# Two attentions and two expert mixtures on eight cores: the second attention's products divided by key tiles, its normalisation moved to ScalarE, all expert sums on TensorE

## The chip, the cores and the metric

One Trainium2 chip, 8 cores, the same program on each with its own data. The metric is device time in microseconds of the slowest core, median of several executions.

## The reference

16 sequences of 512 tokens by 128 features, float32, two per core. LN is a layer normalisation without weights.

```python
n = LN(x);  x = x + n + attention_a(n)        # 16 heads of 64, causal softmax, q/k/v/out without bias
x = x + moe(LN(x))                            # the same weights both times
x = x + attention_b(LN(x))                    # 16 heads of 8
x = x + moe(LN(x))

# attention_b, per head:
scores = (q @ k.T) * 8 ** -0.5 * exp(-alpha * abs(i - j))     # decay by distance, not causal
out    = (softmax(scores) @ v) joined over heads @ Wo.T + bo
# moe: 8 experts, 128 -> 128, the 2 likeliest per token
gate = softmax(x @ Wg + bg);  w = top-2 of gate, divided by their sum, 0 elsewhere
y    = sum over e of w[e] * (We[e] @ x + be[e])
```

## The kernel before

Each core has two sequences, called lanes (l = 0, 1). A tile is 128 tokens, so a lane has four. Every engine runs one program in a written order: the function `run` walks through slots, and in each slot calls, for lane 0 and then for lane 1, what that engine does there. Lane 1 is 4 slots behind (`OFFSET`). A lane's slots are: units of attention a (68), `tail_a` (first mixture, 24), `head_b` (12), units of attention b (68), `tail_b` (second mixture, 24). Engines wait for each other by semaphores only; an instruction that waits holds up all that stands behind it on its engine.

**Attention b.** A unit is one head and one tile of queries, 64 units per lane. In slot n, TensorE computes the scores of unit n (L1355: 64 rows, 512 columns, into one of three banks shared by both lanes) and turns unit n - 3 (L1370: eight transposes of 64 x 64). VectorE, one slot on, multiplies scores by the decay and takes the maximum (L1008); GpSimd subtracts from the maximum (L482); ScalarE, behind the turning, takes the exponential (L658) into one of `PT_SLOTS_B` = 5 slots of probabilities. A score waits until VectorE has freed its bank.

Eight units are a group (4 heads, half of the queries). `values_by_probs_b` (L1308, products at L1322) multiplies a group's probabilities by the values: 4 key tiles x 4 heads, 128 rows and 32 columns of the array each, all in one go in the slot with m % 8 = 1, where m = n - 3. It writes to one bank that both lanes share, so it waits for the other lane's copy (ScalarE, `keep_group`, L645, m % 8 = 3) or, every second time, for the other lane's quad to be normalised (VectorE, `normalise_quad`, L987 and L990). After two groups TensorE turns the quad of four heads (`turn_quad`, L1330, m % 16 = 4). As the lanes are four slots apart, a product of one lane or the other comes every fourth slot.

**In front of it.** In `tail_a`, tiles 0 and 1 of the mixture are scaled and summed by VectorE (`mix`, L891), tiles 2 and 3 are scaled by ScalarE (L698) and summed by TensorE with identity weights (`sum_scaled`, L1143). TensorE turns the gates (L1150), ScalarE copies them (L705), and TensorE multiplies them by the biases (`expert_biases`, L1157). `finish_mix` (L904) adds it all up on VectorE. Expert product 7 of a lane waits until product 4 has left its bank. Then `head_b`: statistics on VectorE (L791 to L809), deviation on GpSimd (L433), normalisation on VectorE (L815), transposes (L1111), projections, splits of queries and keys (L971, L973), 8 DMAs per quad that stack them (L274; some of the first quad's are ScalarE's), and then scores. TensorE runs `CLOCK_TURNS` = 24 idle transposes (L1190) ahead of the first scores and `HEAD_TURNS` = 16 ahead of lane 1's heads (L1410) at the end of attention b.

**The last mixture** is the same code, but GpSimd sums tile 2 of both lanes (`sum_tile`, L447 to L459: additions of 512, 256 and 128 columns, then the residual) and TensorE only tile 3. Stores follow `finish_mix`.

## Time and profile before

| | |
|---|---|
| median of 3 runs | 392.34 us (392.33 to 393.12) |
| the profiled execution | 392.2 us |
| its span, slowest core (4) | 390.4 us; the others 387.9 to 390.1 |
| busy: TensorE, ScalarE, VectorE, GpSimd | 340.7, 259.6, 247.0, 182.7 us |
| attention b, products of the two lanes | 257.8 to 357.5 us |
| last mixture | from about 360 us |

The span runs from the first to the last instruction of a core; the time of an execution has some 1.8 us more around it. In timelines a row is a start, a length, engine, line, operation and the count of instructions that it merges; the brackets say how long the engine had been idle and what released it. PE is TensorE, PEld its weight load, DVE VectorE, ACT ScalarE, POOL GpSimd, SP the engine that issues most DMAs. One float32 matmul is two records at L1322 and one at L1355 and L1370.

### The profile page before, as it was taken

To read this page: it belongs to the slowest core of one execution; us is meant where nothing else is said; L and a number is where in the kernel's file an instruction comes from. 1 tells how busy PE (TensorE), PEld (TensorE's weight loads), DVE (VectorE), ACT (ScalarE), POOL (GpSimd) and SP (SyncE) were. 2 spreads that over 40 slices of the span, in tenths; PEclk is the share of its full clock that TensorE was granted. 3 is DMA by queue.
4 is the path that set the end of the run, shared out by engine and by line. 5 is a ranking of instruction groups with operands and counts; after the bars stand their busy time and mean duration, and the time that the engine had idled before them with its cause. 6 is when DMAs were issued, how large, how long until landed. Compare 5 with 4: busy or idle time off the path is not lost.

```text
span 390.4 us, 10701 instructions; the slowest of 8 cores (387.9 to 390.4 us)
## 1 busy us (share of the span) xinstructions
PE 340.7 (87%) x3708; PEld 251.1 (64%) x3708; DVE 247.0 (63%) x1001; ACT 259.6 (66%) x700; POOL 182.7 (47%) x293
## 2 busy tenths in 40 slices
PE   0587898899889998899899987899999999998993
PEld 0355665666557665665698875666667666766782
DVE  1676655554555455552047795887878878755797
ACT  1349898999999999996203931476767667572382
POOL 2515333433444444444411040898788878772133
PEclk9999899999999999998999999699999999999999
DMA  6830000000000000000000004615114000000001
GB/s 173 234 42 3 0 3 3 1 2 2 3 1 2 3 3 2 2 0 3 2 0 2 0 3 75 121 26 84 26 30 82 6 2 4 2 2 2 1 3 54
DMA packets 11365, 9.78 MB, mean 25 GB/s; under 512 B 2704, under 2 KB 8752, under 8 KB 11312
## 3 DMA queue, kind: packets, MB, share of 16 engines
q1 hardware_dynamic: 9680, 7.86, 10.0%
q10 hardware_dynamic: 1632, 1.25, 1.5%
q8 instruction: 30, 0.49, 0.5%
q14 instruction: 23, 0.19, 0.2%
HBM read 4.38 MB, written 0.52 MB: 13 GB/s over the span
## 4 chain that ended last, share of the span: by engine, by line
PE 65%; DVE 12%; issue 11%; ACT 5%; DMA 4%; POOL 2%; SPq 1%; DVEq 0%; ACTq 0%; POOLq 0%
PE R L1370 9%; PE O L1322 8%; PE O L1218 7%; PE R L1246 7%; PE R L1265 5%; PE O L1103 5%; PE R L1355 5%; PE O L1104 3%; DMA heads_a<-in 3%; PE O L1105 3%; DVE tokens L891 3%; PE R L1304 3%; PE O L1355 2%; ACT units L618 2%; DVE units L931 2%
## 5 line engine op out<-in xcount | busy, mean ns | idle before, releaser
L473 POOL TENSOR_SCALAR units<-units,inverse_sum 128x128 f32<-128x128 f32 (+3 forms) x128 | 66.4, 532 | 98.7 <-DVE inverse_sum L920 98.5
L482 POOL TENSOR_SCALAR units<-units,max_b 128x512 f32<-128x512 f32 x128 | 86.6, 694 | 29.4 <-DVE max_b L1008 29.2
L931 DVE CUSTOM_DVE_ANT_0 units<-R,causal 128x128 f32<-128x128 f32 (+3 forms) x128 | 57.9, 485 | 62.7 <-issue 30.0
L658 ACT ACTIVATE probs_t<-R 128x512 f32<-128x512 f32 x128 | 68.6, 614 | 41.2 <-PE R L1370 40.8
L618 ACT ACTIVATE units<-units,neg_max 128x128 f32<-128x128 f32 (+3 forms) x128 | 72.6, 574 | 5.5 <-DVE neg_max L931 5.5
L1008 DVE CUSTOM_DVE_ANT_0 units<-R,decay 128x512 f32<-128x512 f32 x86 | 56.5, 686 | 14.4 <-issue 11.6
L1370 PE MATMUL R<-ident,units 64*128 64x64 f32 x1024 | 56.2, 230 | 1.4 <-POOL units L482 0.8
L605 ACT ACTIVATE probs_t<-R 128x128 f32<-128x128 f32 (+3 forms) x128 | 49.4, 444 | 6.2 <-PE R L1265 5.9
L1370 PEld LDWEIGHTS R<-ident,units 64*128 64x128 f32 x1024 | 48.7, 142 | 5.5 <-issue 2.1
L1246 PE MATMUL R<-parts 64*128 64x384 f32 (+3 forms) x384 | 48.9, 349 | 0.6 <-ACT probs_t L605 0.5
L1265 PE MATMUL R<-ident,units 64*128 64x64 f32 x640 | 34.2, 229 | 14.0 <-DVE neg_max L931 10.2
L1265 PEld LDWEIGHTS R<-ident,units 64*128 64x128 f32 x640 | 28.9, 141 | 23.0 <-issue 15.0
L1355 PE MATMUL R<-parts 64*128 64x512 f32 x86 | 40.5, 503 | 2.6 <-DMA parts<-heads_a 0.7
L1218 PE MATMUL O<-probs_t,tokens 128*64 128x512 f32 (+3 forms) x256 | 39.3, 450 | 1.5 <-issue 1.5
L1246 PEld LDWEIGHTS R<-parts 64*128 64x128 f32 x384 | 31.2, 189 | 11.2 <-issue 7.5
L1008 DVE CUSTOM_DVE_ANT_0 units<-O,decay 128x512 f32<-128x512 f32 x42 | 28.8, 686 | 8.6 <-issue 8.6
L1322 PE MATMUL O<-probs_t,heads_a 128*32 128x256 f32 x512 | 31.0, 382 | 1.1 <-DVE tokens L990 1.1
L1218 PEld LDWEIGHTS O<-probs_t,tokens 128*64 128x64 f32 x256 | 18.1, 140 | 20.7 <-issue 17.0
L618 ACT ACTIVATION_READ_ACCUMULATOR units<-units,neg_max 128x1 f32 x128 | 27.0, 211 | 0.0
L433 POOL TENSOR_TENSOR rstd<-var_eps,minus_half 128x4 f32<-128x4 f32 x8 | 8.3, 1040 | 38.7 <-DVE var_eps L809 38.7
L1355 PEld LDWEIGHTS R<-parts 64*128 64x128 f32 x86 | 16.4, 198 | 12.3 <-DVE max_b L1008 7.4
L1322 PEld LDWEIGHTS O<-probs_t,heads_a 128*32 128x32 f32 x512 | 16.0, 109 | 12.1 <-issue 3.4
(146 smaller groups left out, 589.1 us busy)
## 6 DMA issues: line engine op xcount, KB each, us to landing
parts<-heads_a SPq DMA_DIRECT2D x58, 64.0 KB, 2.4
heads_a<-in SPq DMA_DIRECT2D x2, 512.0 KB, 10.8
tokens<-in SPq DMA_DIRECT2D x2, 256.0 KB, 6.0
probs_t<-in ACTq DMA_DIRECT2D x2, 256.0 KB, 6.8
probs_t<-in SPq DMA_DIRECT2D x2, 256.0 KB, 9.5
wo_sb<-in SPq DMA_DIRECT2D x1, 512.0 KB, 13.4
out<-tokens SPq DMA_DIRECT2D x4, 128.0 KB, 1.9
decay<-in SPq DMA_DIRECT2D x1, 448.0 KB, 6.8
```

Source lines behind the costliest of these rows:

```text
L473: nc.gpsimd.tensor_scalar(probs_a[l][:, m % P_SLOTS[A], 0:cols], probs_a[l][:, m % P_SLOTS[A], 0:cols], inverse_sum[l][:, m:m + 1], 1.0, A ...
L482: nc.gpsimd.tensor_scalar(logits_b[l][:, m % P_SLOTS[B], :], logits_b[l][:, m % P_SLOTS[B], :], -1.0, max_b[l][:, m:m + 1], ALU.mult, ALU. ...
L618: nc.scalar.activation(probs_a[l][:, e % P_SLOTS[A], 0:cols], probs_a[l][:, e % P_SLOTS[A], 0:cols], ACT.Exp, scale=-1.0, bias=neg_max[l][ ...
L658: nc.scalar.activation(probs_tb[l][:, t // 2 % PT_SLOTS_B, :, P * (i % 2):P * (i % 2) + P].rearrange("p j (a c) -> p a j c", a=2), turned_ ...
L931: nc.vector.tensor_tensor_reduce(out=probs_a[l][:, n % P_SLOTS[A], 0:cols], in0=scores_bank(l, n)[:, 0:cols], in1=causal[:, SEQ - cols:SEQ ...
L1008: nc.vector.tensor_tensor_reduce(out=logits_b[l][:, e % P_SLOTS[B], :], in0=single_bank(l, e), in1=decay[:, first:first + SEQ], scale=1.0, ...
L1218: mm = nc.tensor.matmul(O[l][DK * hh:DK * hh + DK, P * j:SEQ], v_a[l][:, j, DK * (h % V_HEADS):DK * (h % V_HEADS) + DK], probs_t[l][:, h % ...
L1246: mm = nc.tensor.matmul(scores_bank(l, n)[:, 0:cols], q[rows, slot, queries], k[rows, slot, 0:cols], start=(which == 0), stop=(which == 2))
L1265: mm = nc.tensor.transpose(to[:, half, HALF_P * j:HALF_P * j + HALF_P], of[rows, P * j:P * j + P], ident[rows, rows])
L1322: mm = nc.tensor.matmul(shared_bank[ROW * hh:ROW * hh + ROW, HALF * half:HALF * half + HALF], v_b[l][:, j, QUAD * g + hh:QUAD * g + hh + 2 ...
L1355: nc.tensor.matmul(single_bank(l, n), q_stack[l][rows, g, P * i:P * i + P], k_pad[l][rows, 2 * (g % 2) + hh // 2, :], start=True, stop=Tru ...
L1370: mm = nc.tensor.transpose(to[:, half, HALF_P * j:HALF_P * j + HALF_P], of[rows, P * j:P * j + P], ident[rows, rows])
```

## The change

- `values_by_probs_b` takes a key tile j. Tiles 0 to 2 are issued where the whole product was, tile 3 one slot later (`GROUP_AT`); only each lane's last group is issued in one go. `PT_SLOTS_B` goes from 5 to 6, and two helpers' buffers move for it.
- The normalisation ahead of attention b is ScalarE's: VectorE computes `shift` = -mean / deviation, ScalarE four activations per lane. Lane 0's statistics follow directly on its `finish_mix`; GpSimd computes the deviation before it pads the values; TensorE's transposes of lane 0's input come a slot sooner.
- GpSimd's `sum_tile` is gone; TensorE sums tiles 2 and 3 in both mixtures, and `finish_mix` has two operations instead of three. In the first mixture ScalarE copies the turned gates before it scales in the same slot, and TensorE does the biases a slot sooner.
- `HEAD_TURNS` goes from 16 to 8.

```diff
-PT_SLOTS_B = 5
+PT_SLOTS_B = 6
-POOL_TILE = MIX_TILES
-POOL_SUMS = [[False, False], [True, True]]
-POOL_STEPS = 4
-HEAD_TURNS = 16
-GROUP_AT, KEEP_AT, TURN_AT, NORMALISE_AT = 1, 3, 4, 5
-NORMALISE_B_AT = [1, 3]
+HEAD_TURNS = 8
+GROUP_AT = [1,1,1,2]
+KEEP_AT, TURN_AT, NORMALISE_AT = 3, 4, 5
+TURN_INPUT_AT = [3, 4]
+NORMALISED_BY_ACT = [(B, 0)]
+NORMALISE_B_AT = [0, 3]
...
+        shift = sbs("shift", [P, TILES])
-        qk_f = [t[:, TB:TB + 2 * SEQ].rearrange("p (a q) -> p a q", a=2) for t in arena]
-        heads_b_t, raw_b = [t[:, 0, :] for t in qk_f], [t[:, 1, :] for t in qk_f]
+        qk_f = [t[:, TB - 2 * SEQ:TB].rearrange("p (a q) -> p a q", a=2) for t in arena]
+        heads_b_t, raw_b = [t[:, 0, :] for t in qk_f], [t[:, 7, :] for t in heads_a]
...
 GpSimd; sum_tile and its calls are removed:
             def head_b(l, k):
                 if k == 0:
+                    inverse_deviation(l, B, 0)
+                if k == 1:
                     pad_values(l)
-                if k == 1:
-                    inverse_deviation(l, B, 0)
...
 ScalarE:
+            def normalise(l, stage, j, src):
+                if (stage, j) in NORMALISED_BY_ACT:
+                    act.wait_ge(shift_ready[l], NORMALISED_BY_ACT.index((stage, j)) + 1)
+                    for i in range(TILES):
+                        nc.scalar.activation(normed[l][:, i, :], src[:, i, :], ACT.Identity, bias=shift[l][:, i:i + 1],
+                                             scale=rstd[l][:, i:i + 1]).then_inc(normed_ready[l], 1)
 in mixture:
+                if k == SCALE_AT[stage] and stage == A:
+                    transposed_gates(l, stage)
                 if 0 <= k - SCALE_AT[stage] < SCALED_PRODUCTS:
                     scale_product(l, stage, MIXED_PRODUCTS + k - SCALE_AT[stage])
-                if k == SCALE_AT[stage] + 1:
+                if k == SCALE_AT[stage] + 1 and stage == B:
                     transposed_gates(l, stage)
 in head_b:
+                if k == [2, 3][l]:
+                    normalise(l, B, 0, stream[l])
...
 VectorE, in normalise:
                 dve.wait_ge(rstd_ready[l], nth(stage, 2, j + 1))
+                if (stage, j) in NORMALISED_BY_ACT:
+                    nc.vector.scalar_tensor_tensor(out=shift[l][:, :], in0=mean_var[l][:, :, 0], scalar=-1.0, in1=rstd[l][:, :],
+                                                   op0=ALU.mult, op1=ALU.mult).then_inc(shift_ready[l], 1)
+                    return
 in finish_mix:
-                dve.wait_ge(summed[l], summed_until(l, stage))
+                dve.wait_ge(summed[l], nth(stage, SCALED_PRODUCTS, SCALED_PRODUCTS))
+                for src, tiles in ((stream, slice(0, MIX_TILES)), (resid, slice(MIX_TILES, TILES))):
 in tail_a (removed from head_b, k == 0):
+                if k == TAIL_SLOTS[A] - 1:
+                    dve.wait_ge(mixed[l], 2)
+                    deviations(l, B, 0, stream[l])
...
 TensorE:
-            def values_by_probs_b(l, r):
+            def values_by_probs_b(l, r, j):
 (its waits now under "if j == 0", its loop over j gone, pvb_done raised with j == TILES - 1)
-                    if m % GROUP == GROUP_AT and m > GROUP:
-                        values_by_probs_b(l, m // GROUP - 1)
+            def products_b(l, n):
+                m = n - LAG[B]
+                for j, at in enumerate(GROUP_AT):
+                    r, place = divmod(m - GROUP - at, GROUP)
+                    if place == 0 and 0 <= r < GROUPS - 1:
+                        values_by_probs_b(l, r, j)
 in mixture:
-                if k == SCALE_AT[stage] + 2:
+                if k == SCALE_AT[stage] + 1 + stage:
                     expert_biases(l, stage)
-                if MIXED_PRODUCTS + k - SCALE_AT[stage] - 2 in summed_products(stage, l):
+                if 0 <= k - SCALE_AT[stage] - 2 < SCALED_PRODUCTS:
                     sum_scaled(l, stage, MIXED_PRODUCTS + k - SCALE_AT[stage] - 2)
 in head_b:
-                if k == 4:
+                if k == TURN_INPUT_AT[l]:
                     transpose_input(l, B, 0)
```

## Rows read from the trace of the kernel before

**Rows 1.** The page: busy time of each engine, share of the span, instructions.
```profile
PE 340.7 (87%) x3708; PEld 251.1 (64%) x3708; DVE 247.0 (63%) x1001; ACT 259.6 (66%) x700; POOL 182.7 (47%) x293
```

**Rows 2.** Windows by period: stretch, length, busy time of the engines, clock, DMA.
```profile
270.50:277.24 6.74, 6.63 (x110) 4.62 (x109) 5.32 (x21) 4.33 (x9) 5.80 (x9) 1.00 0.49 80
277.24:284.41 7.17, 6.66 (x109) 4.68 (x109) 6.23 (x24) 4.80 (x10) 5.85 (x10) 1.00 0.00 0
...
290.76:297.10 6.34, 6.20 (x106) 4.27 (x105) 4.97 (x17) 4.41 (x10) 5.39 (x9) 1.00 0.45 77
```

**Rows 3.** Chain of waits, 290.5 to 297.3: shares by line.
```profile
by line: PE O L1322 34.4%; PE R L1370 30.2%; PE R L1355 23.7%; PE O L1355 7.1%; issue 6.4%; DVE max_b L1008 0.7%; DVEq L296 0.5%
```

**Rows 4.** Timeline, TensorE, 290.5 to 297.3: start, us, engine, line, operation.
```profile
290.76 1.93 PE L1322 MATMUL O<-probs_t,heads_a 128*32 128x256 f32 x32
292.63 0.49 PE L1355 MATMUL R<-parts 64*128 64x512 f32 x1
...
293.31 0.47 PE L1355 MATMUL R<-parts 64*128 64x512 f32 x1
...
293.43 0.47 PE L1355 MATMUL O<-parts 64*128 64x512 f32 x1
...
295.93 0.50 PE L1355 MATMUL R<-parts 64*128 64x512 f32 x1
...
297.10 0.42 PE L1322 MATMUL O<-probs_t,heads_a 128*32 128x256 f32 x4
```

**Rows 5.** Timeline, TensorE, 270.4 to 284.6.
```profile
275.16 0.48 PE L1355 MATMUL O<-parts 64*128 64x512 f32 x1
...
275.56 0.66 PE L1330 MATMUL O<-ident,probs_t 128*128 128x128 f32 x4
276.15 0.50 PE L1355 MATMUL R<-parts 64*128 64x512 f32 x1
...
284.41 0.42 PE L1322 MATMUL O<-probs_t,heads_a 128*32 128x256 f32 x4 [0.37 <-DVE tokens L990]
```

**Rows 6.** Timeline, VectorE, 290.5 to 297.3.
```profile
293.30 0.69 DVE L1008 CUSTOM_DVE_ANT_0 units<-R,decay 128x512 f32<-128x512 f32 x1 [1.37 <-issue]
```

**Rows 7.** Timeline, 218 to 262: first mixture to first scores.
```profile
219.03 4.31 ACT L698 ACTIVATE heads_a<-R,gates 128x128 f32<-128x128 f32 x16
...
219.37 0.68 PE L1157 MATMUL O<-be_sb,gates_t 128*128 128x128 f32 x4
...
223.94 0.48 PE L1103 MATMUL R<-we_hi,parts 128*128 128x512 f32 x1
...
224.72 0.61 PE L1157 MATMUL O<-be_sb,gates_t 128*128 128x128 f32 x4
...
239.69 2.78 PE L1190 MATMUL R<-ident 128*128 128x128 f32 x24
...
243.16 0.46 PE L1355 MATMUL R<-parts 64*128 64x512 f32 x1 [0.69 <-DMA parts<-heads_a]
```

**Rows 8.** Windows, 230 to 280: the clock stands before the DMA share.
```profile
240.00:260.00 20.00, 17.75 (x210) 13.33 (x209) 15.64 (x48) 8.81 (x16) 14.30 (x22) 0.83 0.54 95
```

**Rows 9.** Timeline, 350 to 391: end of the second attention.
```profile
358.46 1.91 PE L1190 MATMUL R<-ident 128*128 128x128 f32 x16
...
358.95 0.48 DVE L990 TENSOR_TENSOR tokens<-O,inverse_b 128x32 f32<-128x32 f32 x4
```

**Rows 10.** Timeline, 370 to 391: last mixture.
```profile
374.18 1.13 DVE L891 SCALAR_TENSOR_TENSOR tokens<-heads_a,gates,tokens 128x128 f32<-128x128 f32 x4
...
376.82 3.00 POOL L455 TENSOR_TENSOR heads_a<-heads_a 128x512 f32<-128x512 f32 x3 [10.45 <-ACT heads_a L698]
...
377.05 0.91 PE L1157 MATMUL O<-be_sb,gates_t 128*128 128x128 f32 x6
...
378.35 2.15 DVE L891 SCALAR_TENSOR_TENSOR tokens<-heads_a,gates,tokens 128x128 f32<-128x128 f32 x4
...
387.01 0.62 DVE L904 TENSOR_TENSOR tokens<-tokens,O 128x256 f32<-128x256 f32 x2
```

More of the change, by code:

```diff
@@ L103 @@
 LANE_SLOTS = TAIL_B_AT + TAIL_SLOTS[B]
-def summed_products(stage, l):
-    return [n for n in range(MIXED_PRODUCTS, len(PRODUCTS)) if not (POOL_SUMS[stage][l] and PRODUCTS[n][0] == POOL_TILE)]
 def unit_a(n):
@@ L284, in nth @@
             return stage * per + k
-        def summed_until(l, stage):
-            return sum(len(summed_products(s, l)) for s in range(stage + 1))
-        def pool_steps(l, stage, k):
-            return POOL_STEPS * sum(POOL_SUMS[s][l] for s in range(stage)) + k
         def hold(eng, passed):
@@ L523, in tail_b @@
                     inverse_deviation(l, B, 1)
-                if k == SCALE_AT[B] + 2 and POOL_SUMS[B][l]:
-                    sum_tile(l, B)
             def round_weights(raw, hi):
@@ L707, in mixture @@
             def mixture(l, stage, k):
+                if k == NORM_AT[stage] + 2:
+                    normalise(l, stage, 1, resid[l])
                 if k == NORM_AT[stage] + 4:
@@ L1155, in expert_biases @@
                 pe.wait_ge(gt_ready[l], nth(stage, 1, 1))
-                for i in range(POOL_TILE + POOL_SUMS[stage][l]):
+                for i in range(MIX_TILES):
                     nc.tensor.matmul(O[l][:, P * i:P * i + P], gates_t[l][:, :], be_sb[:, i, :], start=True, stop=True)
@@ L1306, in project_a @@
                 mm.then_inc(woa_done[l], 1)
-            def values_by_probs_b(l, r):
-                pe.wait_ge(ptb_ready[l], GROUP * (r + 1))
+            def values_by_probs_b(l, r, j):
                 g, half = r // 2, r % 2
-                if r % 2 == l:
-                    if l == 0 and r == 0:
-                        pe.wait_ge(vb_ready[1], 1)
-                    else:
-                        pe.wait_ge(hb_ready[1 - l], (r + l) // 2)
-                else:
-                    pe.wait_ge(ob_ready[1 - l], r + l)
-                for j in range(TILES):
-                    for hh in range(QUAD):
-                        mm = nc.tensor.matmul(shared_bank[ROW * hh:ROW * hh + ROW, HALF * half:HALF * half + HALF], v_b[l][:, j, QUAD * g + hh:QUAD * g + hh + 2, :].rearrange("p h c -> p (h c)"),
-                                              probs_tb[l][:, (QUAD * r + HEAD_ORDER.index(hh)) % PT_SLOTS_B, j, :], start=(j == 0), stop=(j == TILES - 1))
-                mm.then_inc(pvb_done[l], 1)
+                if j == 0:
+                    pe.wait_ge(ptb_ready[l], GROUP * (r + 1))
+                    if r % 2 == l:
+                        if l == 0 and r == 0:
+                            pe.wait_ge(vb_ready[1], 1)
+                        else:
+                            pe.wait_ge(hb_ready[1 - l], (r + l) // 2)
+                    else:
+                        pe.wait_ge(ob_ready[1 - l], r + l)
+                for hh in range(QUAD):
+                    mm = nc.tensor.matmul(shared_bank[ROW * hh:ROW * hh + ROW, HALF * half:HALF * half + HALF], v_b[l][:, j, QUAD * g + hh:QUAD * g + hh + 2, :].rearrange("p h c -> p (h c)"),
+                                          probs_tb[l][:, (QUAD * r + HEAD_ORDER.index(hh)) % PT_SLOTS_B, j, :], start=(j == 0), stop=(j == TILES - 1))
+                if j == TILES - 1:
+                    mm.then_inc(pvb_done[l], 1)
             def turn_quad(l, g):
@@ L1391, in step_b @@
                 turn_lanes_b({l: n}, n + OFFSET * l)
-                rest_b(l, n)
+                products_b(l, n)
+                quads_b(l, n)
             def both_b(n):
@@ L1466, in tail_b @@
                 if k == 0:
-                    values_by_probs_b(l, GROUPS - 1)
+                    for j in range(TILES):
+                        values_by_probs_b(l, GROUPS - 1, j)
                 if k == 2:
```

40 lines of the change are left out of this document (9 added, 31 removed).

## The prediction, made before the change was run

> **What bounds the kernel now.** I read the page first: TensorE is busy 87% of the span, ScalarE 66%, VectorE 63% [rows 1]. A busy share is an average, so I went on by stages, to those that the change touches: the second attention, the stretch in front of it, the last mixture.
>
> In the second attention both lanes advance in slots of two units, and every fourth slot ends in one product of probabilities with values (16 matmuls, 32 records). Three kinds of period stand there: 6.34 us plain, 6.74 us where a quad is turned in it, 7.17 us where the product waits for VectorE's quad [rows 2]. Fourteen products (7 groups in each of two lanes) are followed by more units of their lane, and these the change divides; the last group of each lane stays whole.
>
> The chain of waits through a plain period has TensorE on nearly all of it [rows 3], but TensorE alone would be quicker. Behind a product the scores start at 292.63, 293.31 and 293.43 [rows 4]: a slot costs 0.80 us, 0.68 to its second score and 0.12 on to the next slot's first. In the last slot it is 0.68 to the second score, 0.40 from there to the product (as from the second score at 275.16 to the next operation on 128 rows at 275.56 [rows 5]), and from product to score 292.63 - 290.76 = 1.87. That is 3 x 0.80 + 0.68 + 0.40 + 1.87 = 5.35 of 6.34. In the other 1.0 TensorE waits for VectorE to free a bank of scores: the score at 295.93 starts 3.30 after the first, where three slots are 2.40. VectorE needs 8 x 0.61 = 4.9 us a period (a row of 0.69, of which 0.08 overlaps the read of its accumulator) and sits idle 1.37 behind the product [rows 6], as only three banks of scores lie ahead of it. So a plain period is VectorE's 4.9 us and the hole that a product tears into its supply.
>
> **The division of the products.** The first three key tiles (24 records) keep their place, the fourth (8 records) comes a slot later. Records start in sets of four: one set lasts 0.42, so the other seven follow at (1.93 - 0.42) / 7 = 0.215 [rows 4]. The first part then takes 1.87 - 2 x 0.215 = 1.44 to the next score, the small one 0.215 + 0.42 - 0.06 = 0.58 (0.06 as between 1.93 and 1.87). The small part also makes a 0.12 passage between two scores one of 0.40 to another shape. TensorE pays 0.40 - 0.12 + 0.58 - 0.43 = 0.43 per division.
>
> Plain period, from the first score behind the first part (time 0): VectorE starts at 293.30 - 292.63 = 0.67 and has two units until 0.67 + 2 x 0.61 + 0.04 = 1.93. The second score is at 0.68, the small part at 1.08, the next score at 1.66, VectorE's third unit at 2.33. A hole of 0.40 opens. VectorE runs on from there without one, so the score that waited for it at 3.30 waits until 3.70. The product is shorter by 0.43. The period moves by -0.03, eight times: -0.2.
> Period with a turned quad: TensorE is the limit from the third slot on, whose score waited only 0.1 there. The quad costs 0.40 + 0.59 - 0.12 [rows 5]. All starts shift by 0.42 and 0.43 comes back: 0, three times.
> Third kind: it ends with VectorE's quad, then the product [rows 5]. The long hole is shorter by 0.43, the new one is 0.40: -0.03, three times, -0.1. Together -0.3.
> Bounds: below, the 0.40 hole never opens, VectorE having a score in hand: -0.40 each, -5.6. Above, TensorE becomes the limit all through: +0.43 each, +6.0. I stay in the middle, since TensorE has 1.0 in hand in eight of fourteen periods, and VectorE no further score at 1.93.
>
> The 0.40 passage is what the trace shows between scores (64 rows) and operations on 128 rows; scores among themselves pass in 0.12 [rows 4, 5]. The Trainium skill, page "TensorEngine Tiling (Array Packing)", section "Tiling Modes", says that changing the tiling mode drains TensorE. The trace agrees with it, and taken alone that rule speaks against the division, which adds such a change on either side of the small part.
>
> The sixth slot for probabilities keeps ScalarE from waiting for the product's later end. Its cover is ScalarE's idle time behind each product; with five slots ScalarE's exponentials of the next two units would wait for the small part. Priced at nothing.
>
> **The stretch before the second attention.** Off VectorE come the two lanes' eight normalisations, lane 1's four of which stand between its deviation and lane 0's last split. On come one small product each on VectorE and four activations each on ScalarE. The trace has no such activation; ScalarE scales blocks of that size at 4.31 / 16 = 0.27 [rows 7]. Four are 1.1 at least, and 1.6 if the bias adds half; I take 1.2, about what VectorE needs. Lane 0's statistics no longer stand behind four mixes (1.1), and GpSimd computes the deviation before it pads. Both together let lane 0's keys be stacked 1.1 to 1.4 sooner.
> But the first score at 243.16 cannot follow that far: 24 clock-keeping transposes stand ahead of it on TensorE, from 239.69 to 242.47 [rows 7], behind lane 1's projections, and lane 1 gains little. In the first mixture ScalarE now takes the turned gates ahead of its scalings, so lane 1's first scaling waits until its gates are turned, just ahead of the expert product at 223.94; that product needs the bank which the scaling frees and comes some 0.9 later. Lane 1's last sum stands behind lane 0's transposes of input. Against both stands that VectorE no longer has lane 0's normalisation and statistics in front of lane 1's. I take -0.1 for lane 1, the score at about 242.4: -0.7. Bounds: -1.4 (stacking alone sets it), +0.5 (the 0.9 gets through to the score, less what VectorE gives).
> Over 240 to 260 the granted clock is 0.83 [rows 8], so of these 20 us some 20 x 0.17 / 0.5 = 6.8 run at the lower level, 1.2 GHz of 2.4, after TensorE had run in pieces. I leave that as it is.
>
> **The end.** Eight of 16 clock-keeping transposes go. The 16 start at 358.46 and take 1.91, 1.75 to the next start; what they wait beside is VectorE's quad, done at 359.43 [rows 9]. Eight end at about 359.35, so the heads are turned from 359.5 instead of 360.1. Behind them lane 0's input waits for its normalisation, so I pass on 0.35 of the 0.6: -0.35.
> GpSimd's sums of the third tile (3.00 for one lane) go, and TensorE sums that tile. In the first mixture TensorE has all sums already: from the biases to lane 1's last expert product is 223.94 - 219.37 = 4.57, on to its biases 0.78 [rows 7], and lane 1's own sums are again 4.5. From the biases at 377.05 that gives 377.05 + 4.57 + 0.78 + 4.5 = 386.9. VectorE's last addition started at 387.01 [rows 10]. VectorE would be done sooner, for beside GpSimd's sum four mixes took 2.15 instead of 1.13: it drops off the chain, and TensorE takes its place at the same time. Term 0; bounds -1.5 (VectorE's new end) and +1.0 (one more bias and sum exposed).
> Of those slow mixes the Trainium skill, page "GPSIMD Engine Reference", section "1. Specifications", says that GpSimd shares its SBUF interfaces with VectorE, with contention when VectorE reads two SBUF inputs. The trace agrees: 2.15 against 1.13.
>
> **Sum.** The profiled execution took 392.2 (span 390.4, 1.8 around it), the median of the runs is 0.14 above. 392.2 - 0.3 - 0.7 - 0.35 + 0 = 390.85; with 0.14: 391.0. Without the loop's term it is 391.3.
>
> **Rivals.**
> (0) The forecast, chance 0.40, by itself 390.2 to 392.0.
> (1) The new hole stays covered, 0.20. VectorE finds a score while the fourth tile runs. For it: three banks; against: my count leaves none at 1.93. Half of the bound: 391.3 - 2.8 = 388.5.
> (2) Slower, 0.20: the division makes TensorE the limit. Place: around the small part, 14 times, 0.43 each; in full 391.3 + 6.0 = 397.3, in half of it 394.3. It decides once more than 0.1 per division reaches the period (1.4, above the other gains). For it: no reserve beside a quad, and the passages between shapes; against: 1.0 in hand elsewhere.
> (3) The start gives nothing, 0.12: lane 1's expert product or ScalarE's four activations are late by more than VectorE gives. 391.0 + 0.7 = 391.7, up to 392.2.
> (4) The clock, 0.08: with fewer keeping transposes TensorE falls to 1.2 GHz in the last mixture. A low stretch like that of rows 8 costs half its 6.8 us where TensorE is full, 3.4: 394.4.
>
> **Range and chances.** The predicted time is 391.0; the range reaches down to 388.5 for (1) and up to 394.6 for (3), most of (4) and half of (2). A difference of 0.2% (0.8 us) is about what a measurement of this kernel can tell. Faster, below 391.55: 0.30 of (0) and all of (1), 0.50. Same, to 393.1: 0.10 of (0), all of (3), 0.03 of (2): 0.25. Slower: 0.17 of (2), all of (4): 0.25.
>
> **What would show it.** Plain periods at 6.3; VectorE idle 0.9 and then 0.4 behind a product instead of 1.37; eight-record parts 0.4 behind a score; the first score near 242.4 with the keeping transposes directly ahead; the heads turned at once behind eight transposes; no GpSimd and mixes at 1.13 per four in the last 15 us, TensorE's last sum just ahead of the last addition. Wrong: plain periods over 6.4 or under 6.2, a low clock behind 360, a first score that lane 1 does not set.

## The result, and the profile after

The changed kernel takes 393.66 us (median of 13 executions) against 392.37 us for the kernel before: ratio 1.0033, 95% interval 1.0023 to 1.0043. It is slower, by 0.33%. One execution of each kernel (406.61 and 410.71 us) fell into a slower state, in which cores of one die run at a lower clock; ratios and averages leave such executions out. The profiled execution took 393.5 us with a span of 391.7; its slowest core is core 1, and where no core is named the rows are of core 1.

The page, busy time as in [rows 1], and below it two rows of the view by cores: span and mean granted clock.

```profile
PE 346.0 (88%) x3732; PEld 254.1 (65%) x3732; DVE 244.1 (62%) x991; ACT 264.9 (68%) x708; POOL 176.6 (45%) x285
```

```profile
core 1: 391.7 us, clock 0.970
...
core 6: 389.5 us, clock 0.973
```

TensorE has 24 more instructions (32 for the third tile's sums, less eight transposes) but 5.3 us more busy time. What an operation takes at half clock is busy time too, so the clock has to be looked at.

**The loop.** Windows by period, as in [rows 2].

```profile
265.95:272.26 6.31, 6.17 (x106) 4.04 (x105) 5.09 (x17) 4.51 (x10) 5.39 (x9) 1.00 0.44 74
272.26:278.81 6.55, 6.55 (x110) 4.49 (x109) 5.38 (x22) 4.47 (x10) 5.73 (x9) 1.00 0.49 79
278.81:285.99 7.18, 6.65 (x110) 4.45 (x110) 6.36 (x24) 5.07 (x11) 5.99 (x10) 1.00 0.01 2
285.99:292.25 6.26, 6.05 (x105) 4.28 (x105) 4.94 (x17) 4.01 (x10) 4.59 (x8) 1.00 0.08 15
```

The plain periods went from 6.34 to 6.26 and 6.31, the one with a turned quad from 6.74 to 6.55, the one that waits for VectorE's quad not at all (7.17, 7.18). Timeline of TensorE through the period with the quad, from 272.26, as in [rows 4, 5]: L1306 is a product, L1340 a score.

```profile
272.26 1.50 PE L1306 MATMUL O<-probs_t,heads_a 128*32 128x256 f32 x24
273.69 0.50 PE L1340 MATMUL R<-parts 64*128 64x512 f32 x1
...
274.31 0.47 PE L1340 MATMUL R<-parts 64*128 64x512 f32 x1
...
274.71 0.64 PE L1306 MATMUL O<-probs_t,heads_a 128*32 128x256 f32 x8
275.28 0.49 PE L1340 MATMUL O<-parts 64*128 64x512 f32 x1
...
275.89 0.47 PE L1340 MATMUL R<-parts 64*128 64x512 f32 x1
276.08 0.47 PE L1340 MATMUL R<-parts 64*128 64x512 f32 x1
```

The parts are as forecast: 1.43 to the next score (forecast 1.44), 0.40 from the second score to the small part, 0.57 behind it (0.58). So are VectorE's two holes in place of one (1.37 in the plain period of [rows 6], 1.30 in the one with a quad), only smaller than forecast (0.9 and 0.4). In the plain period from 265.95 they are 0.93 and 0.29.

```profile
274.37 0.69 DVE L992 CUSTOM_DVE_ANT_0 units<-R,decay 128x512 f32<-128x512 f32 x1 [0.86 <-issue]
...
275.95 0.69 DVE L992 CUSTOM_DVE_ANT_0 units<-O,decay 128x512 f32<-128x512 f32 x1 [0.27 <-issue]
```

From first score to last score the changed kernel needs 103.6 to 103.8 us on its eight cores, the kernel before 105.1 to 105.4: 1.5 us gained.

**In front of the second attention** they are lost again. Timeline of TensorE, as in [rows 7]; L1095 turns a lane's input, L1163 and L1168 are its projections, L1174 the keeping transposes.

```profile
228.37 0.94 PE L1095 MATMUL O<-ident,tokens 128*128 128x128 f32 x4
...
231.87 1.05 PE L1168 MATMUL O<-bv_sb,probs_t 128*128 128x128 f32 x8
234.59 1.54 PE L1095 MATMUL O<-ident,tokens 128*128 128x128 f32 x4 [1.66 <-ACT tokens L556]
236.91 2.04 PE L1163 MATMUL R<-probs_t,bq_sb 128*128 128x512 f32 x2 [0.78 <-ACT probs_t L524]
238.74 1.91 PE L1163 MATMUL R<-probs_t,bk_sb 128*128 128x512 f32 x2
240.45 1.91 PE L1168 MATMUL O<-bv_sb,probs_t 128*128 128x128 f32 x8
242.15 3.06 PE L1174 MATMUL R<-ident 128*128 128x128 f32 x24
245.15 0.50 PE L1340 MATMUL R<-parts 64*128 64x512 f32 x1
```

L1168, the eight value projections, takes 1.05 for lane 0 and 1.91 for lane 1. That is not a wait but the clock. TensorE waited 1.66 us for ScalarE's normalisation of lane 1, 0.78 more for ScalarE's copy, and then ran at 0.50, which is 1.2 GHz of 2.4. Windows of the same stretch, clock in the third column from the end, as in [rows 8]:

```profile
234.00:236.00 2.00, 1.24 (x4) 0.55 (x4) 1.97 (x4) 1.65 (x4) 1.14 (x2) 0.97 0.00 0
236.00:238.00 2.00, 1.22 (x3) 0.61 (x3) 0.37 (x1) 0.60 (x1) 0.00 (x0) 0.50 0.34 49
238.00:240.00 2.00, 2.00 (x4) 0.90 (x3) 0.23 (x1) 0.69 (x1) 0.00 (x0) 0.50 0.86 170
240.00:242.00 2.00, 2.00 (x9) 1.55 (x8) 1.44 (x4) 0.69 (x1) 0.00 (x0) 0.50 0.25 43
```

The kernel before, core 4, in the same place: TensorE waited 0.78, 1.22 and 0.78 us, and the clock stayed at 1.00.

```profile
235.13 1.10 PE L1111 MATMUL O<-ident,tokens 128*128 128x128 f32 x4 [1.22 <-DVE tokens L815]
237.00 1.10 PE L1179 MATMUL R<-probs_t,bq_sb 128*128 128x512 f32 x2 [0.78 <-ACT probs_t L554]
```

```profile
236.00:238.00 2.00, 1.22 (x4) 0.58 (x5) 1.47 (x3) 0.60 (x1) 0.00 (x0) 1.00 0.00 0
238.00:240.00 2.00, 2.00 (x14) 1.52 (x13) 0.91 (x2) 1.34 (x2) 0.00 (x0) 1.00 0.76 125
```

ScalarE's part of it in the changed kernel, the normalisations of the two lanes:

```profile
227.27 1.65 ACT L556 ACTIVATE tokens<-tokens,shift,rstd 128x128 f32<-128x128 f32 x4 [0.24 <-DVE shift L799]
...
234.04 1.65 ACT L556 ACTIVATE tokens<-tokens,shift,rstd 128x128 f32<-128x128 f32 x4 [1.28 <-DVE shift L799]
```

From here on I count a low stretch by what it loses: its length times (1 - clock). That is a bound, as not all work waits for TensorE. A low stretch ahead of the first scores loses 1.7 or 3.4 us. In the kernel before, 4 cores lose 1.7 there; in the changed one 4 cores lose 3.4, three 1.7, and core 6 none. From the second block of lane 0's output projection in the first attention (189.94 in the kernel before, 189.25 in the changed one) to the first score, cores without such a loss need 53.2 to 53.3 before and 53.0 after. With 1.7 lost it is 53.9 to 54.1 before and 54.5 to 54.7 after, with 3.4 lost 55.9 or 56.0. So the larger loss costs 2.9 us on the way to the first score. (A further low stretch between 242 and 258, among the first scores, stands in both kernels on every core. So does one at the very end, where TensorE has nothing left to do; I don't count it.)

**The end.** TensorE, as in [rows 9, 10]:

```profile
358.89 1.04 PE L1174 MATMUL R<-ident 128*128 128x128 f32 x8
359.92 0.66 PE L1401 MATMUL R<-ident,tokens 128*128 128x128 f32 x4
...
362.94 0.24 PE L1087 MATMUL O<-wg_hi,parts 128*128 128x8 f32 x1 [0.52 <-DVE parts L766]
...
378.45 0.68 PE L1141 MATMUL O<-be_sb,gates_t 128*128 128x128 f32 x4
...
383.02 0.48 PE L1087 MATMUL R<-we_hi,parts 128*128 128x512 f32 x1
...
386.47 1.95 PE L1127 MATMUL O<-heads_a,ident 128*128 128x128 f32 x16
```

and VectorE, whose last work now waits for TensorE's sums; its mixes run at 1.13 per four throughout:

```profile
379.23 1.13 DVE L879 SCALAR_TENSOR_TENSOR tokens<-heads_a,gates,tokens 128x128 f32<-128x128 f32 x4
...
388.46 0.42 DVE L888 TENSOR_TENSOR tokens<-tokens,O 128x256 f32<-128x256 f32 x1 [1.26 <-PE O L1127]
```

Here too a low stretch is new: six cores lose 1.7 us each somewhere between 352 and 370, where the kernel before loses nothing on any. From the last score to the end, cores with that loss need 42.8 or 42.9 us and those without 41.3; in the kernel before it is 41.8 to 42.0. Windows of core 1:

```profile
364.00:366.00 2.00, 2.00 (x11) 1.68 (x11) 1.40 (x10) 0.60 (x1) 0.83 (x1) 0.90 0.00 0
366.00:368.00 2.00, 2.00 (x6) 1.53 (x5) 1.67 (x8) 1.21 (x3) 0.20 (x1) 0.50 0.01 4
368.00:370.00 2.00, 2.00 (x10) 1.66 (x9) 0.51 (x4) 1.30 (x3) 0.00 (x0) 0.75 0.00 0
```

### The profile page after: what moved, and what is told of

Same layout as the page of the kernel before. It is cut to its first block, busy times and chain, and to the rows that moved or that the text cites. A ratio compares the mean times of both kernels' runs of the same rounds, so it can differ in the third digit from the quotient of the medians.

```text
span 391.7 us, 10739 instructions; the slowest of 8 cores (388.1 to 391.7 us)
## 1 busy us (share of the span) xinstructions
PE 346.0 (88%) x3732; PEld 254.1 (65%) x3732; DVE 244.1 (62%) x991; ACT 264.9 (68%) x708; POOL 176.6 (45%) x285
## 4 chain that ended last, share of the span: by engine, by line
PE 71%; issue 10%; DVE 8%; ACT 5%; DMA 3%; POOL 2%; SPq 0%; DVEq 0%; ACTq 0%; POOLq 0%
PE R L1355 9%; PE O L1306 9%; PE R L1230 7%; PE O L1202 7%; PE R L1249 5%; PE O L1087 5%; PE R L1340 4%; PE O L1088 3%; DMA heads_a<-in 3%; PE O L1089 3%; PE O L1127 3%; PE R L1288 3%; PE R L1087 2%; PE R L1089 2%; PE R L1088 2%
## 5 line engine op out<-in xcount | busy, mean ns | idle before, releaser
L1355 PE MATMUL R<-ident,units 64*128 64x64 f32 x1024 | 59.6, 232 | 1.2 <-POOL units L456 1.2
L1355 PEld LDWEIGHTS R<-ident,units 64*128 64x128 f32 x1024 | 51.0, 142 | 5.3 <-POOL units L456 2.1
L1249 PE MATMUL R<-ident,units 64*128 64x64 f32 x640 | 34.2, 228 | 13.7 <-DVE neg_max L915 9.5
L1249 PEld LDWEIGHTS R<-ident,units 64*128 64x128 f32 x640 | 28.9, 140 | 22.7 <-issue 14.8
L1340 PE MATMUL R<-parts 64*128 64x512 f32 x86 | 41.0, 502 | 1.3 <-DVE max_b L992 0.9
L1202 PE MATMUL O<-probs_t,tokens 128*64 128x512 f32 (+3 forms) x256 | 38.0, 438 | 1.6 <-issue 1.6
L1306 PE MATMUL O<-probs_t,heads_a 128*32 128x256 f32 x512 | 33.8, 384 | 1.6 <-DVE tokens L974 1.6
L1340 PEld LDWEIGHTS R<-parts 64*128 64x128 f32 x86 | 16.5, 196 | 11.9 <-issue 6.3
L1306 PEld LDWEIGHTS O<-probs_t,heads_a 128*32 128x32 f32 x512 | 14.0, 109 | 13.7 <-issue 6.8
## 6 DMA issues: line engine op xcount, KB each, us to landing
heads_a<-in SPq DMA_DIRECT2D x2, 512.0 KB, 11.5
```

Source lines behind the costliest of these rows:

```text
L1202: mm = nc.tensor.matmul(O[l][DK * hh:DK * hh + DK, P * j:SEQ], v_a[l][:, j, DK * (h % V_HEADS):DK * (h % V_HEADS) + DK], probs_t[l][:, h % ...
L1249: mm = nc.tensor.transpose(to[:, half, HALF_P * j:HALF_P * j + HALF_P], of[rows, P * j:P * j + P], ident[rows, rows])
L1306: mm = nc.tensor.matmul(shared_bank[ROW * hh:ROW * hh + ROW, HALF * half:HALF * half + HALF], v_b[l][:, j, QUAD * g + hh:QUAD * g + hh + 2 ...
L1340: nc.tensor.matmul(single_bank(l, n), q_stack[l][rows, g, P * i:P * i + P], k_pad[l][rows, 2 * (g % 2) + hh // 2, :], start=True, stop=Tru ...
L1355: mm = nc.tensor.transpose(to[:, half, HALF_P * j:HALF_P * j + HALF_P], of[rows, P * j:P * j + P], ident[rows, rows])
```

## The experiments

They ran on several chips, each beside the kernel before on its own, whose median there was 391.7 to 392.4. So kernels are best compared by their ratios; where a difference is given as a median and by the ratios, the second is the safer. Columns: median, ratio with interval; from the profiled execution the cores that lose 3.4 and 1.7 us ahead of the first scores (at 232 to 244), and those that lose 1.7 behind 350, the very end left out; last, the mean over all cores and executions of span x (1 - clock), the very end included.

| run | us | ratio | 3.4 / 1.7 ahead | behind 350 | lost per core |
|---|---|---|---|---|---|
| kernel before | 392.37 | 1 | 0 / 4 | 0 | 6.9 to 7.6 |
| changed kernel | 393.66 | 1.0033 [1.0023, 1.0043] | 4 / 3 | 6 | 9.9 |
| changed, 16 transposes | 394.15 | 1.0052 [1.0039, 1.0065] | 7 / 1 | 5 | 9.7 |
| changed, VectorE normalises | 391.67 | 0.9990 [0.9975, 1.0006] | 0 / 1 | 5 | 8.0 |
| changed, products whole | 393.68 | 1.0043 [1.0030, 1.0056] | 6 / 2 | 3 | 9.4 |
| before + division | 390.28 | 0.9965 [0.9950, 0.9979] | 0 / 2 | 0 | 8.2 |
| before + 8 transposes | 391.90 | 1.0011 [0.9986, 1.0037] | 0 / 1 | 1 | 7.8 |
| before + sums | 392.26 | 1.0011 [0.9997, 1.0025] | 0 / 1 | 0 | 7.1 |
| before + division, sums | 390.32 | 0.9962 [0.9949, 0.9976] | 0 / 4 | 0 | 6.9 |
| changed, 16, pause filled | 391.45 | 0.9982 [0.9959, 1.0005] | 0 / 1 | 4 | 7.0 |
| before + division, sums, 8 | 390.99 | 0.9982 [0.9971, 0.9993] | 0 / 4 | 8 | 8.1 |
| changed, whole, 16 | 393.28 | 1.0044 [1.0031, 1.0057] | 3 / 5 | 0 | 8.5 |
| before + division, sums, pause filled | 390.20 | 0.9957 [0.9942, 0.9971] | 0 / 0 | 3 | 6.4 |
| the same, first scores filled too | 390.84 | 0.9969 [0.9955, 0.9983] | 0 / 0 | 1 | 3.0 |
| changed, gates in the old order | 394.32 | 1.0062 [1.0036, 1.0089] | 7 / 1 | 8 | 10.5 |
| changed, both pauses filled | 389.52 | 0.9945 [0.9927, 0.9963] | 0 / 4 | 0 | 6.4 |
| before + division, sums, 8, end filled | 389.91 | 0.9962 [0.9943, 0.9981] | 0 / 2 | 0 | 6.9 |
| all three places filled, 16 | 389.23 | 0.9935 [0.9915, 0.9954] | 0 / 0 | 0 | 2.4 |

**The changed kernel with one part undone.** First the number of keeping transposes ahead of lane 1's heads.

```diff
-HEAD_TURNS = 8
+HEAD_TURNS = 16
```

> The changed kernel with the 16 clock-keeping transposes ahead of lane 1's heads restored (8 in the change). Clock theory: the low stretch behind 360 us, 1.7 us on the cores that set the time, goes away, and the 0.7 us that eight transposes take come back: 1.0 us quicker than the changed kernel (392.7 against 393.7), about the time of the kernel before. Rival (the low clock there has another cause, or costs nothing): the low stretch stays and the kernel is 0.6 us slower than the changed one, 394.3.

394.15 us, 0.5 over the changed kernel instead of 1.0 under it. The low stretches behind 350 stay, on five cores. The number of transposes alone is not their cause.

Then the normalisation ahead of the second attention back on VectorE, with all that moved for it (of the edit only the settings are shown; statistics and padding go back to their old places too).

```diff
-NORMALISED_BY_ACT = [(B, 0)]
-NORMALISE_B_AT = [0, 3]
-TURN_INPUT_AT = [3, 4]
+NORMALISED_BY_ACT = []
+NORMALISE_B_AT = [1, 3]
+TURN_INPUT_AT = [4, 4]
```

> The changed kernel with the stretch ahead of the second attention as before: VectorE normalises, GpSimd pads first, statistics and transposes at their old places. Clock theory: the move to ScalarE shifted TensorE's pauses so that two low stretches in place of one or none stand between 234 and 244 us; with it undone at most 1.7 us are lost there, as before, the first score is 53.3 to 54.0 us behind the first projection of attention a (56 on the slow cores of the change), and the whole is 1.5 to 2 us quicker than the changed kernel: 391.9. Rival (the order of gates and the sums in the first mixture cause it): the first score stays at 55 to 56 and the time within 0.5 us of the changed kernel's.

391.67 us, 0.43% under the changed kernel, and the losses of 3.4 us ahead of the first scores are gone on all cores. Behind 350 five cores still lose 1.7. This part carries most of the loss.

Then the products in one go again.

```diff
-GROUP_AT = [1,1,1,2]
+GROUP_AT = [1,1,1,1]
```

> The changed kernel with each product of values in one go again, six slots kept. If the division gains the 1.5 us that the traces show between the first and the last score (105.2 before, 103.7 after), this kernel is 1.5 us slower than the changed one: 395.2, and first to last score take 105.2. Rival (the division costs 0.43 us each, and another part gained the 1.5 us): it is quicker than the changed kernel.

393.68 us. Its scores take 105.2 to 105.4 us, as before the change, so the division is what saves 1.5 there. But the expected 395.2 is missed, and with 16 transposes the kernel with whole products is even the quicker one (393.28 against 394.15, ratios 1.0044 and 1.0052 with overlapping intervals). So in the changed kernel the time does not show what the division saves among the scores. Why is open: in this execution more cores lose ahead of the first scores, fewer behind 350.

**One part alone on the kernel before.** The division with its sixth slot for probabilities:

```diff
-PT_SLOTS_B = 5
-GROUP_AT, KEEP_AT, TURN_AT, NORMALISE_AT = 1, 3, 4, 5
+PT_SLOTS_B = 6
+GROUP_AT = [1,1,1,2]
+KEEP_AT, TURN_AT, NORMALISE_AT = 3, 4, 5
```

> The kernel before with the division and the sixth slot alone. If the division gains 1.5 us by itself, 390.9, a ratio of 0.996. By the forecast of the division's term (-0.3) 392.1. By the rival (TensorE as the limit) 394 or more.

390.28 us: -1.4 us (0.0035 of 392, interval -2.0 to -0.8). The scores take 103.5 to 103.9 us.

Eight transposes alone:

```diff
-HEAD_TURNS = 16
+HEAD_TURNS = 8
```

> The kernel before with 8 instead of 16 clock-keeping transposes ahead of lane 1's heads, alone. If these transposes keep the clock up: 0.7 us less on a core whose clock stays whole, and a low stretch of 1.7 us behind 350 on several cores, none before; about 1.0 us slower, 393.1. Rival (they keep nothing; the low stretches there come with the other parts of the change, as the run of the changed kernel with 16 suggests): 0.4 to 0.7 us quicker, 391.5, and whole clock behind 350.

391.90 us, no difference that can be measured. Lane 1's heads come 0.7 us earlier, but from the last score to the end seven cores need 41.6 or 41.8 us instead of 41.8 to 42.0: of the 0.7 some 0.3 arrives. The eighth is low at 362 to 366 and needs 42.8.

The sums alone, and the division with the sums:

```diff
-POOL_SUMS = [[False, False], [True, True]]
+POOL_SUMS = [[False, False], [False, False]]
```

> The kernel before with all sums of the last mixture on TensorE instead of GpSimd's part, alone. By the forecast's term 0 (392.1, ratio 1.000), from the last biases to the end 7.6 us on every core instead of 8.4, against a later start of lane 1's biases by 0.8. Rival (TensorE's sums are exposed): 1 us slower, 393.1.

> The kernel before with the division, the sixth slot and all sums on TensorE; head of the second attention and 16 transposes as before. If gains add: as the division alone, 390.3 to 390.7. If the low clock behind 350 belongs to the sums or to the division: 391.5 or more, with low stretches there.

392.26 us alone (1.0011, interval 0.9997 to 1.0025), and 390.32 with the division against 390.28 without: the sums are worth nothing either way. Against the second of these the changed kernel with 16 transposes differs by the normalisation on ScalarE and the order of the gates, and costs 0.0090 x 392 = 3.5 us more.

**The clock or the wait?** Twelve idle transposes fill TensorE's pause ahead of lane 1's input. They shorten no wait and add work.

```diff
                 if k == TURN_INPUT_AT[l]:
+                    if l == LANES[-1]:
+                        keep_clock(duo[2][:, 0, :], 12)
                     transpose_input(l, B, 0)
```

> The changed kernel with 16 transposes ahead of the heads, and 12 more idle transposes (1.3 us) in TensorE's pause of 1.66 us ahead of lane 1's transposes of input, in the head of the second attention. Clock theory: the low stretch of 3.4 us at 234 to 244 becomes rarer or shorter, first score 53 to 54 us behind the first projection of attention a instead of 56, 2 us quicker than the changed kernel with 16: 392.0. Rival (the low clock there has another cause, the pause plays no part): no difference, 394, or later by what the filler delays.

391.45 us, 2.7 us under the same kernel without them. Core 2 of this run, TensorE, then windows:

```profile
230.72 1.47 PE L1174 MATMUL R<-ident 128*128 128x128 f32 x12
232.55 1.48 PE L1095 MATMUL O<-ident,tokens 128*128 128x128 f32 x4 [0.35 <-ACT tokens L556]
...
236.60 1.05 PE L1168 MATMUL O<-bv_sb,probs_t 128*128 128x128 f32 x8
237.49 2.78 PE L1174 MATMUL R<-ident 128*128 128x128 f32 x24
240.21 0.50 PE L1340 MATMUL R<-parts 64*128 64x512 f32 x1
```

```profile
234.00:236.00 2.00, 1.22 (x4) 0.68 (x4) 0.33 (x1) 0.60 (x1) 0.00 (x0) 1.00 0.37 49
236.00:238.00 2.00, 2.00 (x15) 1.59 (x14) 1.24 (x3) 1.38 (x2) 0.00 (x0) 1.00 0.87 169
```

ScalarE's normalisation still sets lane 1's transposes (1.48 long, as they wait block by block), but the projections behind run at 1.00, L1168 in 1.05 instead of 1.91. Seven of eight cores lose nothing there and reach the first score after 53.0 us, as the changed kernel's core without a loss does. So the wait itself costs little; what costs is the clock that falls behind it.

**Combinations.** Division, sums and 8 transposes on the kernel before; the changed kernel with whole products and 16 transposes; and the division with the sums, its pause filled with ten transposes:

> The kernel before with the division and all sums on TensorE (390.3 with 16 clock-keeping transposes), here with 8. If the clock behind 350 falls when the transposes are fewer and the rest is shorter: low stretches on about half of the cores and 391.5, as in the changed kernel with VectorE's normalisation (391.7), which it then explains. Rival (the order of the gates in the first mixture, the other difference to that kernel, explains it): 389.7, 0.6 quicker than with 16, and whole clock behind 350.

> The changed kernel with whole products and 16 clock-keeping transposes: what is left of the change is the head on ScalarE, the gates' order, the sums, and the sixth slot. By the clock theory this head costs 1.5 to 2.5 us through low stretches at 234 to 244 (3.4 us lost on most cores): 394.0, and the first score 55 to 56 us behind the first projection. Rival (the head costs only together with the division or the 8 transposes): 392.2.

> The kernel before with division, all sums on TensorE, and 10 more idle transposes in TensorE's pause ahead of lane 1's transposes of input. Clock theory: the low stretch of 1.7 us at 232 to 240, there on 4 of 8 cores without the filler, is gone; the slowest cores are 0.5 to 0.8 us quicker: 389.7. Rival (the filler delays lane 1 or changes nothing): 390.3 or more.

The first, 390.99 us, is 0.7 over the same kernel with 16 transposes: here all eight cores are low at 358 to 366, none with 16, and over all executions a core loses 8.1 instead of 6.9. The second, 393.28, is 1.0 (by the ratios 1.3) over the sums alone, the price of the normalisation and the order of the gates where products are whole. The third, 390.20, has no low core ahead of the first scores but three behind 350; no gain over 390.32 (ratios 0.9957 and 0.9962), where 389.7 was expected.

Six more idle transposes each behind lane 0's third and fourth score, where the clock is low in every kernel so far:

```diff
                 scores_b([(l, n)] if n < UNITS else [])
+                if l == 0 and n in (2, 3):
+                    keep_clock(duo[2][:, 0, :], 6)
                 turn_lanes_b({l: n}, n + OFFSET * l)
```

> The same with 12 more idle transposes among the first scores of the second attention (6 behind lane 0's third and 6 behind its fourth). Clock theory: the low stretch of 3.4 us at 244 to 254, on every core so far, becomes shorter or goes; first to last score 102.5 instead of 103.7; 388.9. Rival (the stretch comes all the same, since TensorE's work there is small whatever is added): 389.7 to 390.5.

390.84 us. The low stretch at 242 to 256 is gone on all cores, the scores take 102.8 instead of 103.7, and seven cores end at 385.5 to 386.4; core 4 ends at 389.4, having started its scores 1.5 to 2.4 later than the others and then fallen to a mean clock of 0.57 at 352 to 356. The kernel's time is that of its slowest core, so this saves nothing yet; 388.9 was expected.

**What was left open: the gates, and the clock behind 350.** The gates' copy and the biases in their old slots:

```diff
-                if k == SCALE_AT[stage] and stage == A:
-                    transposed_gates(l, stage)
...
-                if k == SCALE_AT[stage] + 1 + stage:
+                if k == SCALE_AT[stage] + 2:
                     expert_biases(l, stage)
```

> The changed kernel, but in the first mixture ScalarE copies the turned gates one slot later, behind its scaling, and TensorE does the biases a slot later, as before the change. Theory: only the normalisation on ScalarE opens the longer pause ahead of the second attention, the order of the gates does not; then this stays at the changed kernel's time, ratio 1.003 to 1.004, with 3.4 us lost to the clock at 234 to 244 on about half of the cores. Rival: part of the loss is the order of the gates (the late expert product of lane 1, TensorE half busy at 223 to 224); then it gains 0.4 to 0.8 us, ratio 1.001 to 1.002.

394.32 us, seven cores lose 3.4 us; at a ratio of 1.0062 it is no better than the changed kernel, and 1.003 to 1.004 was expected. The order of the gates is not the cause; the normalisation on ScalarE is.

Then fillers at the end, 6 transposes ahead of lane 0's output projection and 4 ahead of its first gate logits: in the changed kernel together with the 12 of above, in the kernel whose eight cores were all low, and in the kernel with the first scores filled.

```diff
                 if k == PROJECT_B_AT[l]:
+                    if l == 0:
+                        keep_clock(duo[2][:, 0, :], 6)
                     project_b(l)
+                if k == GATE_AT[B] and l == 0:
+                    keep_clock(duo[2][:, 0, :], 4)
```

> The changed kernel (8 keeping transposes) with idle transposes where TensorE stands: 12 ahead of lane 1's transposes of input before the second attention, 6 ahead of lane 0's output projection behind it, 4 ahead of lane 0's first gate logits of the last mixture. Theory that pauses make both low stretches: no low clock at 234 to 244 and none behind 350 beyond one core in eight, 389.5 to 390.5 us, ratio 0.993 to 0.996. Rival: behind 350 the clock falls for another reason than these pauses; then 391 to 391.6 as with the first pause filled alone, ratio 0.997 to 0.999, and 1.7 us lost behind 350 on four cores or more.

> The kernel before with the divided products, the sums on TensorE and 8 keeping transposes (390.99 us, 1.7 us lost to the clock at 360 to 366 on all 8 cores), now with 6 idle transposes ahead of lane 0's output projection and 4 ahead of its first gate logits. Theory that the pauses of 0.7 and 0.5 us at 351 and 359 make that low stretch: it is gone on at least six cores, 389.6 to 390.1 us, ratio 0.993 to 0.995. Rival: it comes from elsewhere; the time stays at 390.8 to 391.2, ratio 0.997 to 0.9985.

> The kernel before with the divided products, the sums on TensorE, 16 keeping transposes, idle transposes in the pause ahead of the second attention (10) and behind lane 0's third and fourth score (6 and 6), and now also 6 ahead of lane 0's output projection and 4 ahead of its first gate logits. Without the last two it took 390.84 us, as one core fell to the lower clock at 352 to 356 while six ended at 385.5 to 386.4. Theory that pauses at the end do it: no low clock behind 350 on any core, 387.5 to 388.5 us, ratio 0.987 to 0.991. Rival: the low stretch falls on one core or another whatever is filled: 390 to 391, ratio 0.995 to 0.998.

No core of the three is low behind 350, apart from the very end. Windows of core 3 with division, sums and 8 transposes, and then of core 3 of the same with the end filled:

```profile
360.00:362.00 2.00, 2.00 (x13) 1.90 (x13) 1.62 (x11) 0.00 (x0) 0.00 (x0) 0.70 0.00 0
362.00:364.00 2.00, 2.00 (x6) 1.52 (x6) 1.35 (x7) 0.60 (x1) 1.02 (x1) 0.50 0.02 4
```

```profile
360.00:362.00 2.00, 2.00 (x12) 1.68 (x12) 1.46 (x10) 0.69 (x2) 0.55 (x1) 1.00 0.01 4
362.00:364.00 2.00, 2.00 (x11) 1.43 (x10) 1.42 (x7) 1.80 (x4) 0.48 (x1) 1.00 0.00 0
```

The changed kernel falls to 389.52 us: by the ratios 3.5 less than without fillers (4.1 by the medians) and 1.5 less than with 16 transposes and the first pause filled. The second falls to 389.91, 0.8 less by the ratios (1.1 by the medians, the intervals overlap). The third falls to 389.23, the best of all: 0.65% under the kernel before and 1.0% under the changed one, but short of the 387.5 to 388.5 expected. In its profiled execution every core needs 197.9 or 198.0 us from the second block of lane 0's output projection to the end; that they end between 384.5 and 388.2 is all in when they get there, 186.6 to 190.2, a stretch that no experiment touched. With the pauses filled, ScalarE's normalisation need not be undone.

## Why the prediction was wrong

It said 391.0 us and faster; the kernel is slower, at 393.66. That this lies inside the range is no merit of the forecast, as the range reached that far for rivals (2) and (4). By its steps:

- **The head stretch, -0.7, is the step that failed.** Its mechanical half is 0.3 us at most: cores without a loss need 53.0 instead of 53.2 to 53.3, but with the old head and the division or the sums alone such cores also needed 53.0 to 53.3. The keeping transposes are directly ahead of it and its wait of 0.69 for the stacking is gone, as forecast. But lane 1 is not earlier: its transposes start 45.3 us behind the block of lane 0's output projection named above, 45.2 before. Four activations on ScalarE take 1.65, not 1.2, and start 0.20 after VectorE began `shift`. The Trainium skill, page "Trainium Architecture — The Big Picture", section "The five engines, in one table", names simple arithmetic as what ScalarE is not for. The trace agrees: 1.65 us for the four blocks against 1.11 by VectorE at L815 in the kernel before.
- The other half, the clock, was set to nothing without a reason. "I leave that as it is" stood behind the 6.8 us at low clock of [rows 8]. The change moves TensorE's pauses there: from 0.78, 1.22 and 0.78 us to one of 1.66 and one of 0.78. With them up to 3.4 us are lost, and the first score comes 2.9 us later for it. Undoing the part removes the losses of 3.4, and filling the pause removes them without undoing it, for 2.7 us. That the clock falls behind the pause is shown; why on one core and not on another is not.
- **The clock was a rival** (4), chance 0.08, but for the last mixture alone, for 3.4 us, with fewer keeping transposes as its cause. There six cores did lose, 1.7 us each, which costs 1.6; "a low clock behind 360" stood among its signs of being wrong. The cause was half right. With the division and the sums alone, 8 transposes instead of 16 put eight cores low where none was; in the changed kernel 16 transposes cure nothing.
- **The division, -0.3,** had the right sign, and was mis-sized: -1.4 by the run, -1.4 from the first product to the fifteenth (91.0 us from 257.81 in the kernel before, 89.6 from 259.67 after). Seven plain periods (the prediction had eight) give 0.5, three with a turned quad 0.8, the last short one 0.2. In the changed kernel undoing the division moved the time by nothing that can be measured; a core loses 9.9 us to the clock there with divided products and 9.4 with whole ones (9.7 and 8.5 with 16 transposes). The quad period was read wrongly: "TensorE is the limit from the third slot on, whose score waited only 0.1 there". The rows of it that the prediction passed over, TensorE of the kernel before, stand behind this list: a pair of scores that could follow in 0.19 stands at 273.79 and 274.40. So TensorE waited 0.4 for VectorE there, not 0.1, and that room takes up the small part. After, the pair stands at 275.89 and 276.08. Rival (2), TensorE becoming the limit, fell with it; rival (1), the hole covered by itself, did too: the hole of 0.27 is there.
- **The sums, 0,** were right, with 4.57 from biases to lane 1's last expert product (378.45 to 383.02), the number taken from the first mixture, and VectorE waiting for TensorE at the very end.
- **The eight transposes, -0.35:** from the end of the last product to the heads the changed kernel takes 2.0 instead of 2.7 us. At full clock 0.3 of it reaches the end, as forecast: 41.6 us from the last score instead of 41.9 with 8 transposes alone, 41.3 instead of 41.6 in the changed kernel. By time the transposes gave -0.7 in the changed kernel, nothing alone and +0.7 with division and sums; there the low stretch takes it back. Another 0.3, from 41.9 to 41.6 with 16 transposes, comes with what ScalarE took over and the gates; by what way is not shown.
- Rival (3), the start gives nothing, was near in the mechanics (0 to -0.3) and blind to the clock.

```profile
273.16 0.47 PE L1355 MATMUL O<-parts 64*128 64x512 f32 x1
...
273.79 0.50 PE L1355 MATMUL R<-parts 64*128 64x512 f32 x1
...
274.40 0.50 PE L1355 MATMUL R<-parts 64*128 64x512 f32 x1
```

Here is the way of the slowest core of either kernel in the profiled executions, in us:

| stretch | before, core 4 | changed, core 1 | a changed core that loses nothing there |
|---|---|---|---|
| start to the second block of lane 0's output projection | 189.9 | 189.2 | |
| from there to the first score | 53.2 | 55.9 | 53.0 |
| first to last score | 105.2 | 103.7 | 103.7 |
| last score to the end | 42.0 | 42.9 | 41.3 |
| span | 390.4 | 391.7 | |

So the change saves 0.2, 1.5 and 0.7 where the clock stays up, and the clock takes 2.9 and 1.6 on the cores that lose in both places. The -0.7 of the first row is a difference between cores (187.0 to 189.9 before, 187.1 to 189.9 after) in a part that the change leaves alone. Averaged over the recorded executions the core that ends last loses 11.5 us to the clock over its whole span, against 8.4 to 9.2 in the kernel before, and the mean over all cores is 9.9 against 6.9 to 7.6.

**Open:** which cores fall. In the kernel before, core 4 stands still for 0.78, 1.22 and 0.78 us and keeps its clock; in the changed kernel core 6 has the pauses of core 1 and keeps it too. Filling ten transposes at 230 us, which changes nothing at the end, put three cores low behind 350. Why whole products leave fewer cores low is not settled either. Which core falls where is seen in one execution per kernel only; over all executions there is just the sum, the last column of the table. It bears out the normalisation on ScalarE (9.7 and 9.9, against 6.9 and 8.0 without it) and both fillers (7.0 and 6.4). The pauses behind 350 alone don't explain the fall there either: lane 0's, of 0.73 and 0.69 us, stand in both kernels.

## What to carry to other kernels

Where TensorE runs in pieces, price a moved wait by what the clock does behind it, not by its length alone: here a wait that cost nothing by itself cost up to 2.9 us in work at 1.2 GHz. Idle transposes in the pauses themselves paid back 2.7, 1.5 and 0.8 us by the ratios, where a larger block of them elsewhere gave nothing in the changed kernel; where little was lost, filling a pause gave nothing either. And where an engine is said to be the limit, look through the whole period for pairs of its operations that should be back to back and are not: that is the room which a new operation can take.

## What the runs showed of the hardware

- The granted clock differs between cores that run the same program with the same pauses, in one execution: 0.969 to 0.981 in the mean of the changed kernel. The kernel's time is that of the slowest of eight, so a stretch that is low on a few cores can cost as much as on all.
- A low stretch loses 1.7 or 3.4 us, seldom 5.1, in every kernel here, apart from the one that the end of the kernel cuts off. What it costs depends on the place: 1.7 lost ahead of the first scores came to 0.6 to 0.9 us in the kernel before and 1.5 to 1.7 in the changed one.
- TensorE's busy share has to be read with its clock. Over 350 to 370, core 4 of the kernel before is busy 17.7 of 20 us at clock 1.00, core 1 of the changed kernel 17.6 at 0.91, where the same work takes longer and so less is done; with the pauses filled it is 18.5 to 19.4 at 1.00.
- In the profiled executions the granted clock is 1.00 or 0.50; a value between them is a window that holds both.
